# First layer and gram in plain float32, and ScalarE's chunk first in a tile, in a CIN tower on one Trainium2 core

## The chip, the cores and the metric

The kernel runs on one core of one Trainium2 chip. The metric is the time of one execution in device microseconds; the median of several runs is compared. Its engines are TensorE (PE; PEld is its weight load), VectorE (DVE), ScalarE (ACT), GpSimd (POOL) and SyncE (SP), whose queue issues most DMAs.

## The reference

For each of 1024 samples 40 rows of 16 numbers are gathered from 40 tables (e: 1024 x 40 x 16). Three layers of compressed interaction follow, each with 128 outputs, and then a small MLP:

```python
x = e
for k in (k0, k1, k2):                       # k0: 128 x 40 x 40, k1, k2: 128 x 128 x 40
    x = jnp.einsum('bhd,bmd,ohm->bod', x, e, k)
    outputs.append(jnp.sum(x, axis=-1))
z = jnp.concatenate(outputs, axis=1)         # 1024 x 384
h = jnp.concatenate([z, dense_ctx], axis=1)
h = jnp.maximum(h @ W_top1 + b_top1, 0.0)    # 512
h = jnp.maximum(h @ W_top2 + b_top2, 0.0)    # 256
y = h @ W_top3
```

Everything is float32.

## The kernel before, in words

**Groups, tiles, slots.** The 1024 samples go in 32 groups of 32. A group's 512 columns (sample and d) are four tiles (NT) of 128 columns. For a tile, the second layer is worked out as ten chunks (NC): chunk c holds four of the 40 rows m of x0, and TensorE makes y = x1 of the tile times k1 for these four m and all 128 outputs, 512 columns in one PSUM bank (`second_layer`, L422). So a group has 40 slots s = 10 j + c. Five banks (YB) go round: TensorE starts slot s only when slot s - 5 has been used. y then has to be multiplied by x0 of the tile (one number a partition and m) and summed over m.

**Who uses a chunk.** `KINDS` says it for the ten chunks of a tile. V: VectorE takes it (`add_chunk`, L714), multiplies and adds into accumulator 0; its first, chunk 0, is one multiplication that begins the sum. P and A: ScalarE multiplies it (`weight_chunk`, L579) into a slot of `sums`; P slots are added up by GpSimd into accumulator 1 (L358), A has a slot of its own. `sum_tile` (L736) reduces the three slots and four m, 1536 numbers for each of 128 outputs, to x2 of the tile, one tile later, behind chunk SUM_AT.

**Hi and lo parts.** TensorE multiplies float32r data in one pass of reduced precision. So operands are split: hi is a rounding, lo the rest, and three products hi x hi, lo x hi, hi x lo are added. The second layer does so throughout. In the first layer (`first_layer`, L395) x1 of the next group is the sum of seven products of `w0` with pairs of x0 (`pair_products`, L680); three of the seven (`SPLIT`) are done in hi/lo parts made by ScalarE (`round_pairs`) and VectorE (`low_pairs`), four in plain float32. A plain float32 matmul stands in the trace as two instructions.

**Gram.** The third layer needs only sums over d, so for each tile x2 is multiplied with a block diagonal of x0 (`gram_of_tile`, L439; three hi/lo products, 328 columns; `round_x2` on ScalarE and `low_x2` on VectorE make the parts). ScalarE copies the result (`keep_gram`). This is done two tiles later, behind chunk GRAM_AT. After every eighth group TensorE runs the third layer on the grams of 256 samples (L498) and the MLP, in the middle of a group.

**The next group.** While group g runs, VectorE multiplies the seven pairs of g + 1 behind its slots `PAIR_SLOTS`, with the copy xa that ScalarE makes behind `XA_SLOT`; TensorE's first layer follows behind `P_SLOTS`; x1 is split behind `X1_SLOTS_VEC` and `X1_SLOT_SCA`; x0 of g + 1 is transposed in tile 3 behind GRAM_AT and copied by `keep_x0t` (L569), also into hi and lo parts for the blocks.

**SP's queue,** in order, a group (`group_loads`, L264): ids; second half of the blocks (`load_blocks`, eight DMAs); the rows that GpSimd gathered for group g + 2 stored to memory (`store_rows`, six DMAs); x0 of g + 2 loaded (`load_x0`, L237: xa, seven windows, x), which waits for the transposes and the first layer of g + 1; first half of the blocks of g + 1. GpSimd's queue holds four adds a tile and ten gathers a group, four each in tiles 0 and 1.

All engines work in their own written order, and loops over pairs of groups (`all_pairs`) jump back at each pair.

Of the kernel before, what the change touches and what calls it, by code (L numbers as in the profile page):

```python
# [29 lines left out]
GN = GB * D  # L30
# [8 lines left out]
MC = 4  # L39
# [14 lines left out]
KINDS = "VPPVPVPPVA"  # L54
# [11 lines left out]
NSUM = 2 + KINDS.count("A")  # L66
# [30 lines left out]
def cin_tower(nc, ids, table_starts, tables, dense_t, k0_pairs, k0_swapped, k1_t, k2_t, w1_z, w1_dense, b1,  # L97
# [7 lines left out]
    with ExitStack() as ctx:  # L105
# [13 lines left out]
        w0_parts = sb("w0_parts", [PR, 2, len(SPLIT), O], f32r)  # L119
# [14 lines left out]
        split_hi, split_lo = sb("split_hi", [PR, len(SPLIT), GN], f32r), sb("split_lo", [PR, len(SPLIT), GN], f32r)  # L134
# [4 lines left out]
        x2 = sb("x2", [128, O])  # L139
        x2_hi, x2_lo = sb("x2_hi", [128, 2, O], f32r), sb("x2_lo", [128, 2, O], f32r)  # L140
        x0t_parts = sb("x0t_parts", [128, NT, 2, M], f32r)
        blocks = sb("blocks", [128, NT, 2, TB, M1], f32r)
# [31 lines left out]
        w0_hi_ready, w0_lo_ready = sem("w0_hi_ready"), sem("w0_lo_ready")  # L174
# [4 lines left out]
        split_hi_ready, split_lo_ready = sem("split_hi_ready"), sem("split_lo_ready")  # L179
# [3 lines left out]
        x0t_ready, x0t_hi_ready, x0t_lo_ready = sem("x0t_ready"), sem("x0t_hi_ready"), sem("x0t_lo_ready")  # L183
# [5 lines left out]
        x2_summed = sem("x2_summed")  # L189
        x2_hi_ready = sem("x2_hi_ready")  # L190
# [37 lines left out]
        def _(sp):  # L228
# [24 lines left out]
            def load_blocks(g, h):  # L253
# [22 lines left out]
            def group_loads(even, e, ids_later=True, later=True, next_group=True):  # L276
# [5 lines left out]
                load_blocks(g, 1)  # L282
# [3 lines left out]
                if next_group:  # L286
                    load_blocks(g + 1, 0)
# [23 lines left out]
            load_blocks(0, 0)  # L311
# [12 lines left out]
        def _(pool):  # L324
# [49 lines left out]
            nc.gpsimd.memset(blocks[:, :, :, :, :].rearrange("n j s b m -> n (j s b m)").bitcast(f32),  # L374
                             0.0).then_inc(blocks_zeroed, 1)
            pool.wait_ge(small_loaded, 32)
            pool.wait_ge(blocks_zeroed, 1)
            nc.gpsimd.tensor_copy(blocks[:, :, 0, :, M:M1],
# [15 lines left out]
        def _(pe):  # L394
            def first_layer(g, c, first=0, last=SPLIT[-1]):  # L395

                if c == first and after_first(g):
                    pe.wait_ge(z0_ready, g)
                if c in SPLIT:
                    n = SPLIT.index(c)  # L400
                    pe.wait_ge(split_hi_ready, g * len(SPLIT) + n + 1)
                    passes = [(w0_parts[:, 0, n], split_hi[:, n]), (w0_parts[:, 1, n], split_hi[:, n]),
                              (w0_parts[:, 0, n], split_lo[:, n])]
                else:
                    pe.wait_ge(pairs_ready, g * NP + c + 1)
                    passes = [(w0[:, c, :], pairs[:, c, :])]
                for i, (left, right) in enumerate(passes):
                    if i == 2:
                        pe.wait_ge(split_lo_ready, g * len(SPLIT) + SPLIT.index(c) + 1)
                    ins = nc.tensor.matmul(x1_ps[:, :], left, right, start=c == first and i == 0,  # L410
                                           stop=c == last and i == len(passes) - 1)
                if c == last:
# [26 lines left out]
            def gram_of_tile(g, j, x0t_used=True):  # L439
                k, p = g * NT + j, j % 2  # L440
                if j == 2 and x0t_used:
                    pe.wait_ge(x0t_hi_ready, g + 2)
# [87 lines left out]
            for c in (c for c in range(NP) if c not in SPLIT):  # L530
                first_layer(0, c)
            pe.wait_ge(w0_hi_ready, 1)
            pe.wait_ge(w0_lo_ready, 1)
            for c in SPLIT:
# [15 lines left out]
        def _(act):  # L550
# [11 lines left out]
            def round_pairs(g, n):  # L562

                act.wait_ge(pairs_ready, g * NP + SPLIT[n] + 1)
                nc.scalar.activation(split_hi[:, n], pairs[:, SPLIT[n], :], ACT.Copy).then_inc(split_hi_ready, 1)  # L565

# [289 lines left out]
```

## Time and profile before

| | |
|---|---|
| median of 3 runs | 1484.65 us (1484.4 to 1488.63) |
| span of the profiled execution | 1489.3 us |
| PE busy | 1344.3 us (90%) |
| DVE busy | 1216.4 us (82%) |
| ACT busy | 1009.5 us (68%) |
| POOL busy | 998.6 us (67%) |
| mean granted TensorE clock | 0.981 of 2.4 GHz |

Busy is the time in which an instruction of the engine was running. On TensorE the instructions overlap in the records, so a busy share there is more than its work. The span is that of one execution, and it lies 4.65 us above the median of the runs.

### The profile page before, as it was taken

What the parts mean: (1) busy time and instruction counts of PE and PEld (TensorE: products, weight loads), DVE (VectorE), ACT (ScalarE), POOL (GpSimd) and SP (SyncE); (2) the same over time, 40 slices, a digit from 0 to 9 for tenths busy, and PEclk for the clock granted to TensorE, in tenths of its full rate; (3) what the DMA queues carried; (4) which work ended last, traced back from release to release, by engine and by line L of the source; (5) the groups of instructions that cost most, each with busy time, mean ns of one, the idle gap of its engine ahead of it and who ended that gap; (6) DMA issues with size and microseconds to landing.
All of it is one profiled execution on the core that took longest, in us unless ns stands there. A gap on an engine that the chain in (4) does not pass through costs nothing.

```text
span 1489.3 us, 25581 instructions
## 1 busy us (share of the span) xinstructions
PE 1344.3 (90%) x5424; PEld 992.5 (67%) x5424; DVE 1216.4 (82%) x2403; ACT 1009.5 (68%) x3587; POOL 998.6 (67%) x870
## 2 busy tenths in 40 slices
PE   1899989989998999989799999898999999999989
PEld 0666666666776666666577666676667766666767
DVE  3699989989649998989746999898991999999980
ACT  2577777677547777777636777676772777777871
POOL 7677767777627786767644777776772677777550
PEclk9899999999999999999999999999999999999998
DMA  5622222212202222222201222222220222221100
GB/s 157 177 62 66 65 64 64 51 30 59 66 21 46 66 66 62 65 63 65 62 13 55 48 47 50 65 63 65 64 64 8 61 64 66 64 50 48 36 5 1
DMA packets 157085, 86.24 MB, mean 58 GB/s; under 512 B 119025, under 2 KB 124209, under 8 KB 156722
## 3 DMA queue, kind: packets, MB, share of 16 engines
q1 hardware_dynamic: 146642, 82.42, 19.7%
q0 software_dynamic: 10240, 2.64, 3.1%
q8 instruction: 31, 0.51, 0.1%
q14 instruction: 76, 0.62, 0.1%
q10 hardware_dynamic: 96, 0.05, 0.0%
HBM read 75.85 MB, written 3.94 MB: 54 GB/s over the span
## 4 chain that ended last, share of the span: by engine, by line
PE 34%; DVE 31%; issue 27%; SPq 2%; DVEq 2%; ACT 2%; DMA 1%; POOL 1%; ACTq 0%
DVE sums L730 15%; PE x_ps L410 7%; PE y_ps L433 6%; PE y_ps L437 5%; PE y_ps L434 5%; PE gram_ps L498 5%; DVE pairs L683 4%; DVE x L741 3%; DVE x_lo L747 3%; PE gram_ps L448 2%; DVE split_lo L688 2%; DVE sums L723 2%; ACT sums L589 1%; PE y_ps L492 1%; DVE z L705 1%
## 5 line engine op out<-in xcount | busy, mean ns | idle before, releaser
L589 ACT ACTIVATE sums<-y_ps,x0t 128x128 f32<-128x128 f32 x3072 | 856.2, 405 | 145.3 <-PE y_ps L437 140.6
L358 POOL TENSOR_TENSOR sums<-sums 128x512 f32<-128x512 f32 x512 | 670.6, 1310 | 386.0 <-ACT sums L589 367.1
L433 PE MATMUL y_ps<-k_hi,x_hi 128*128 128x512 f32 x1280 | 575.2, 449 | 27.1 <-ACT sums L589 13.5
L730 DVE SCALAR_TENSOR_TENSOR sums<-y_ps,x0t,sums 128x128 f32<-128x128 f32 x1536 | 430.3, 342 | 99.6 <-PE y_ps L437 96.1
L434 PE MATMUL y_ps<-k_lo,x_hi 128*128 128x512 f32 x1280 | 510.4, 399 | 0.0
L437 PE MATMUL y_ps<-k_hi,x_lo 128*128 128x512 f32 x1280 | 510.2, 399 | 0.0
L741 DVE TENSOR_REDUCE x<-sums 128x128 f32<-128x1536 f32 x128 | 371.5, 2902 | 0.2 <-ACT sums L589 0.2
L338 POOL DMA_INDIRECT rows<-in_tables,idx x320 | 319.1, 997 | 59.3 <-issue 29.2
L433 PEld LDWEIGHTS y_ps<-k_hi,x_hi 128*128 128x128 f32 x1280 | 243.2, 190 | 142.6 <-DVE sums L730 32.2
L434 PEld LDWEIGHTS y_ps<-k_lo,x_hi 128*128 128x128 f32 x1280 | 244.6, 191 | 74.5 <-issue 29.7
L437 PEld LDWEIGHTS y_ps<-k_hi,x_lo 128*128 128x128 f32 x1280 | 243.3, 190 | 57.9
L410 PE MATMUL x_ps<-pairs,w 120*128 120x512 f32 x256 | 140.2, 631 | 82.3 <-DVE pairs L683 80.2
L683 DVE TENSOR_TENSOR pairs<-pairs,xa_ps 120x512 f32<-120x512 f32 x224 | 151.2, 675 | 19.6 <-ACT xa_ps L560 12.9
L723 DVE TENSOR_TENSOR sums<-y_ps,x0t 128x512 f32<-128x512 f32 x128 | 87.1, 680 | 91.9 <-PE y_ps L437 86.8
L596 ACT ACTIVATE x_hi<-x 128x128 fp32r<-128x128 f32 x128 | 39.8, 311 | 147.6 <-DVE x L741 147.0
L410 PEld LDWEIGHTS x_ps<-pairs,w 120*128 120x128 f32 x256 | 45.3, 195 | 116.6 <-DVE pairs L683 81.0
L688 DVE TENSOR_TENSOR split_lo<-pairs,split_hi 120x512 fp32r<-120x512 f32 x96 | 108.4, 1131 | 0.0
L565 ACT ACTIVATE split_hi<-pairs 120x512 fp32r<-120x512 f32 x96 | 62.6, 653 | 48.5 <-DVE pairs L683 48.5
L747 DVE TENSOR_TENSOR x_lo<-x,x_hi 128x128 fp32r<-128x128 f32 x128 | 77.7, 607 | 0.4 <-ACT x_hi L596 0.4
L601 ACT ACTIVATE gram<-gram_ps 128x328 f32 (+1 forms) x128 | 64.1, 500 | 13.3 <-PE gram_ps L448 13.3
L498 PE MATMUL gram_ps<-gram,k_sb 128*128 128x256 f32 x320 | 72.1, 388 | 0.5 <-ACT gram L601 0.5
L498 PEld LDWEIGHTS gram_ps<-gram,k_sb 128*128 128x128 f32 x320 | 62.5, 196 | 9.8 <-ACT gram L601 0.9
(50 smaller groups left out, 624.2 us busy)
## 6 DMA issues: line engine op xcount, KB each, us to landing
pairs<-x_rows SPq DMA_DIRECT2D x224, 240.0 KB
blocks<-x0t_parts SPq DMA_DIRECT2D x512, 10.0 KB
xa<-x_rows SPq DMA_DIRECT2D x32, 240.0 KB
rows<-in_tables,idx POOLq DMA_INDIRECT x320
x_rows<-rows SPq DMA_DIRECT2D x192, 20.0 KB, 1.6
gram<-in_k_t SPq DMA_DIRECT2D x1, 2560.0 KB, 11.5
x<-x_rows SPq DMA_DIRECT2D x32, 80.0 KB
k_sb<-in_k_t SPq DMA_DIRECT2D x1, 2560.0 KB
```

The lines of the kernel that those rows point to most:

```text
L338: nc.gpsimd.indirect_dma_start(rows[:, e, k], None, tables, bass.IndirectOffsetOnAxis(ap=idx[:, e, k:k + 1], axis=0)).then_inc(gathered[e] ...
L358: nc.gpsimd.tensor_tensor(sums[:, p, 1], sums[:, p, 1], sums[:, p, place(s)], ALU.add).then_inc(terms_added, 1)
L410: ins = nc.tensor.matmul(x1_ps[:, :], left, right, start=c == first and i == 0, stop=c == last and i == len(passes) - 1)
L433: nc.tensor.matmul(ps[:, :], x1_hi[:, e, n], k1_hi[:, k], start=True, stop=False)
L434: nc.tensor.matmul(ps[:, :], x1_hi[:, e, n], k1_lo[:, k], start=False, stop=False)
L437: nc.tensor.matmul(ps[:, :], x1_lo[:, e, n], k1_hi[:, k], start=False, stop=True).then_inc(y_made, 1)
L498: ins = nc.tensor.matmul(zp, k2_sb[:, m, :], gram[:, m, :], start=m == 0, stop=m == M - 1)
L589: ins = nc.scalar.activation(weighted[:, o], y[:, o], ACT.Copy, scale=x0t[:, e, j, m:m + 1])
L683: nc.vector.tensor_tensor(pairs[:, c, :], pairs[:, c, :], xa_ps[0:PR, :], ALU.mult).then_inc(pairs_ready, 1)
L688: nc.vector.tensor_tensor(split_lo[:, n], pairs[:, SPLIT[n], :], split_hi[:, n].bitcast(f32), ALU.subtract).then_inc(split_lo_ready, 1)
L730: ins = nc.vector.scalar_tensor_tensor(acc[:, o], y[:, o], x0t[:, e, j, m:m + 1], acc[:, o], ALU.mult, ALU.add)
L741: nc.vector.tensor_reduce(x2[:, :], sums[:, j % 2, 0:NSUM].rearrange("n s (r o) -> n o (s r)", o=O), AX.X, ALU.add).then_inc(x2_summed, 1)
```

## The change

- The order of kinds in a tile becomes AVPPVPVPPV: ScalarE's own chunk is first and writes accumulator 0 itself; VectorE's first chunk waits for it and adds to it like the others (the one-instruction multiplication goes). Two slots are reduced instead of three.
- The first layer is seven plain float32 products; `round_pairs`, `low_pairs` and the parts of w0 go.
- The gram is one plain float32 product of x2 and blocks loaded straight from x0t; `round_x2`, `low_x2`, `low_x0t` and the second copy in `keep_x0t` go. x2 has two buffers, and the reduction waits for the gram of two tiles before.
- The slots of pair products, of xa, of the first layer, of the x1 split, of the reduction and of the gram are moved. At the third layer, ScalarE's MLP work follows its last chunk of the tile (`MLP_SCA`).

The core of the diff:

```diff
-KINDS = "VPPVPVPPVA"
+KINDS = "AVPPVPVPPV"
-NSUM = 2 + KINDS.count("A")
+NSUM = 2
@@ def place(s)
     if KINDS[c] == "A":
-        return 2 + KINDS[:c].count("A")
+        return 0
-PAIR_SLOTS = [3, 8, 10, 13, 18, 20, 25]
-XA_SLOT = 1
-SPLIT = [3, 4, 5]
-HI_SLOTS, LO_SLOTS = [16, 19, 22], [20, 23, 28]
-P_SLOTS = [9, 13, 17, 24, 28, 32, 30]
-X1_SLOTS_VEC, X1_SLOT_SCA = (33, 38), 36
+PAIR_SLOTS = [1, 4, 6, 9, 11, 14, 16]
+XA_SLOT = 2
+P_SLOTS = [7, 12, 15, 18, 22, 25, 28]
+X1_SLOTS_VEC, X1_SLOT_SCA = (31, 36), 32
-SUM_AT, LOW_AT, ROUND_AT = 5, 8, 7
-GRAM_AT = 4
+MLP_SCA = max(s for s in SCA if s < (MLP_TILE + 1) * NC)
+SUM_AT = 4
+GRAM_AT = 7
@@ load_blocks
-                    sp.wait_ge(x0t_hi_ready, g + 1)
-                    sp.wait_ge(x0t_lo_ready, g + 1)
+                    sp.wait_ge(x0t_ready, g + 1)
...
-                    sp.dma_start(blocks[n, j, :, b, 0:M].rearrange("n j s m -> n (j s) m").bitcast(f32),
-                                 x0t_parts[n, j].rearrange("n j s m -> n (j s) m").bitcast(f32)
-                                 ).then_inc(blocks_loaded[h], 16)
+                    sp.dma_start(blocks[n, j, b, 0:M], x0t[n, e, j, :]).then_inc(blocks_loaded[h], 16)
@@ first_layer
-                if c in SPLIT:
-                    n = SPLIT.index(c)
-                    pe.wait_ge(split_hi_ready, g * len(SPLIT) + n + 1)
-                    passes = [(w0_parts[:, 0, n], split_hi[:, n]), (w0_parts[:, 1, n], split_hi[:, n]),
-                              (w0_parts[:, 0, n], split_lo[:, n])]
...
+                pe.wait_ge(pairs_ready, g * NP + c + 1)
+                ins = nc.tensor.matmul(x1_ps[:, :], w0[:, c, :], pairs[:, c, :], start=c == 0, stop=c == NP - 1)
@@ gram_of_tile
-                for n, (left, part) in enumerate(((x2_hi, 0), (x2_hi, 1), (x2_lo, 0))):
-                    ins = nc.tensor.matmul(gram_ps[:, 0:TB * M1], left[:, p],
-                                           blocks[:, j, part].rearrange("n b m -> n (b m)"), start=n == 0, stop=n == 2)
+                ins = nc.tensor.matmul(gram_ps[:, 0:TB * M1], x2[:, p], blocks[:, j].rearrange("n b m -> n (b m)"),
+                                       start=True, stop=True)
@@ keep_x0t
-                    act.wait_ge(x0t_lo_ready, g)
+                    for h in range(2):
+                        act.wait_ge(blocks_loaded[h], g * (TB * 16) - TB * 16)
...
-                nc.scalar.activation(x0t_parts[:, :, 0], transposed, ACT.Copy).then_inc(x0t_hi_ready, 1)
@@ weight_chunk
-                    act.wait_ge(x2_summed, g * NT + j + FREE - 1)
+                    act.wait_ge(x2_ready, g * NT + j + FREE - 1)
@@ add_chunk
-                if c == 0:
-                    dve.wait_ge(x2_summed, g * NT + j + FREE - 1)
+                if i % KINDS.count("V") == 0:
+                    dve.wait_ge(y_used_sca, g * NS + SCA.index(slots_of("A", j)[0]) + 1 + FREE)
...
-                if c == 0:
-                    nc.vector.tensor_tensor(acc.rearrange("n (m o) -> n m o", m=MC),
-                                            y[:, :].rearrange("n (m o) -> n m o", m=MC),
-                                            x0t[:, e, j, 0:MC].unsqueeze(2).to_broadcast([128, MC, O]),
-                                            ALU.mult).then_inc(y_used_vec, 1)
-                    return
@@ sum_tile
-                dve.wait_ge(y_used_sca, g * NS + SCA.index(slots_of("A", j)[-1]) + 1 + FREE)
                 dve.wait_ge(terms_added, k * NA + NA)
-                dve.wait_ge(x2_ready, k + FREE)
-                nc.vector.tensor_reduce(x2[:, :], sums[:, j % 2, 0:NSUM].rearrange("n s (r o) -> n o (s r)", o=O),
-                                        AX.X, ALU.add).then_inc(x2_summed, 1)
+                dve.wait_ge(gram_made, k + FREE - 1)
+                nc.vector.tensor_reduce(x2[:, j % 2], sums[:, j % 2, 0:NSUM].rearrange("n s (r o) -> n o (s r)", o=O),
+                                        AX.X, ALU.add).then_inc(x2_ready, 1)
```

## Rows read from the trace of the kernel before

**Rows 1.** Window: us; busy PE, PEld, DVE, ACT, POOL; clock, DMA share, GB/s:
```profile
525.00:565.45 40.45, 37.47 (x155) 27.53 (x154) 37.72 (x76) 30.83 (x113) 30.97 (x27) 1.00 0.25 62
```

**Rows 2.** Chain of waits in that stretch: start us, us added to the time, what
```profile
540.50 0.45 PE gram_ps L448 x3
...
562.84 0.37 PE gram_ps L418 x4
...
563.63 0.23 PE y_ps L434
```

**Rows 3.** Timeline of TensorE: start us, us, line, operation, out<-in, count
```profile
542.89 1.02 PE L410 MATMUL x_ps<-pairs,w 120*128 120x512 f32 x2
...
544.45 0.40 PE L433 MATMUL y_ps<-k_hi,x_hi 128*128 128x512 f32 x1
```

**Rows 4.** Timeline of VectorE, the z reduction that runs once a group:
```profile
88.55 0.68 DVE L705 TENSOR_REDUCE z<-x_ps 128x32 f32<-128x512 f32 x1
...
529.32 0.68 DVE L705 TENSOR_REDUCE z<-x_ps 128x512 f32 x1
...
569.73 0.68 DVE L705 TENSOR_REDUCE z<-x_ps 128x512 f32 x1
...
613.79 0.67 DVE L705 TENSOR_REDUCE z<-x_ps 128x512 f32 x1
...
1415.57 0.67 DVE L705 TENSOR_REDUCE z<-x_ps 128x32 f32<-128x512 f32 x1
```

**Rows 5.** Waits: who waited for whom, us in total, times, longest:
```profile
PE x_ps L410 <- DVE pairs L683: 80.2, 38, 28.8
```

**Rows 6.** Behind a jump back: the chain's piece on ScalarE, and a window's clock:
```profile
569.49 3.18 issue
...
577.00:578.00 1.00, 1.00 (x4) 0.82 (x3) 1.00 (x1) 1.00 (x6) 0.86 (x2) 0.50 0.07 10
```

**Rows 7.** The third layer in the chain of the whole span:
```profile
394.87 17.27 PE gram_ps L498 x80
```

**Rows 8.** VectorE's groups (busy us, mean ns), and one chunk on VectorE and ScalarE (timeline):
```profile
L741 DVE TENSOR_REDUCE x<-sums 128x128 f32<-128x1536 f32 x128 | 371.5, 2902 | 0.2 <-ACT sums L589 0.2
L688 DVE TENSOR_TENSOR split_lo<-pairs,split_hi 120x512 fp32r<-120x512 f32 x96 | 108.4, 1131 | 0.0
L723 DVE TENSOR_TENSOR sums<-y_ps,x0t 128x512 f32<-128x512 f32 x128 | 87.1, 680 | 91.9 <-PE y_ps L437 86.8 <-issue 5.0
L747 DVE TENSOR_TENSOR x_lo<-x,x_hi 128x128 fp32r<-128x128 f32 x128 | 77.7, 607 | 0.4 <-ACT x_hi L596 0.4
...
545.57 1.11 DVE L730 SCALAR_TENSOR_TENSOR sums<-y_ps,x0t,sums 128x128 f32<-128x128 f32 x4
...
557.37 1.12 ACT L589 ACTIVATE sums<-y_ps,x0t 128x128 f32<-128x128 f32 x4
```

**Rows 9.** Timeline of GpSimd, gathers between adds in tiles 0 and 1:
```profile
542.88 0.95 POOL L338 DMA_INDIRECT rows<-in_tables,idx  x1 [0.16 <-POOL sums L358]
...
550.20 1.23 POOL L338 DMA_INDIRECT rows<-in_tables,idx  x1 [0.16 <-issue]
```

**Rows 10.** Timeline at the start: the second group's xa issued, copied, first pair product:
```profile
41.25 0.80 SPq L244 DMA_DIRECT2D xa<-x_rows  x1
...
45.19 0.60 ACT L560 ACTIVATE xa_ps<-xa 120x512 f32<-120x512 f32 x1 [0.84 <-DMA xa<-x_rows]
...
46.69 0.69 DVE L683 TENSOR_TENSOR pairs<-pairs,xa_ps 120x512 f32<-120x512 f32 x1 [0.96 <-DMA pairs<-x_rows]
```

**Rows 11.** Timeline of SP's queue in a plain group:
```profile
552.99 4.36 SPq L273 DMA_DIRECT2D x_rows<-rows  x6
563.24 0.90 SPq L244 DMA_DIRECT2D xa<-x_rows  x1
```

**Rows 12.** DMA issues: KB each, median us from issue to landing:
```profile
x_rows<-rows SPq DMA_DIRECT2D x192, 20.0 KB, 1.6
```

**Rows 13.** Timeline of TensorE in the first group, the first gram:
```profile
68.25 0.92 PE L448 MATMUL gram_ps<-blocks,x_hi 128*128 128x328 f32 x2 [5.90 <-DMA blocks<-x0t_parts]
```

More of the change, by code:

```diff
@@ L138, in cin_tower @@
         sums = sb("sums", [128, 2, NSUM + NA, MC * O])
[L139 to L142, printed above, removed]
+        x2 = sb("x2", [128, 2, O])
+        blocks = sb("blocks", [128, NT, TB, M1])
         gram = sb("gram", [O, M1, QB])
@@ L394, in _, with first_layer @@
         def _(pe):
-            def first_layer(g, c, first=0, last=SPLIT[-1]):
-                if c == first and after_first(g):
+            def first_layer(g, c):
+                if c == 0 and after_first(g):
                     pe.wait_ge(z0_ready, g)
-                if c in SPLIT:
-                    n = SPLIT.index(c)
-                    pe.wait_ge(split_hi_ready, g * len(SPLIT) + n + 1)
-                    passes = [(w0_parts[:, 0, n], split_hi[:, n]), (w0_parts[:, 1, n], split_hi[:, n]),
-                              (w0_parts[:, 0, n], split_lo[:, n])]
[L404 to L412, printed above, removed]
+                pe.wait_ge(pairs_ready, g * NP + c + 1)
+                ins = nc.tensor.matmul(x1_ps[:, :], w0[:, c, :], pairs[:, c, :], start=c == 0, stop=c == NP - 1)
+                if c == NP - 1:
                     ins.then_inc(x1_made, 1)
@@ L529, in _ @@
             pe.wait_ge(w0_ready, 1)
[L530 to L534, printed above, removed]
+            for c in range(NP):
                 first_layer(0, c)
@@ L570, in keep_x0t @@
                     act.wait_ge(y_used_vec, g * NV - NV + FREE)
-                    act.wait_ge(x0t_lo_ready, g)
+                    for h in range(2):
+                        act.wait_ge(blocks_loaded[h], g * (TB * 16) - TB * 16)
                 transposed = gram_ps[:, X0T_AT:X0T_AT + NT * M].rearrange("n (j m) -> n j m", j=NT)
                 nc.scalar.activation(x0t[:, e], transposed, ACT.Copy).then_inc(x0t_ready, 1)
-                if after_first(g):
-                    for h in range(2):
-                        act.wait_ge(blocks_loaded[h], g * (TB * 16))
-                nc.scalar.activation(x0t_parts[:, :, 0], transposed, ACT.Copy).then_inc(x0t_hi_ready, 1)
             def weight_chunk(g, e, s):
@@ L613, in group @@
                         keep_xa(g + 1)
-                    if more and s in HI_SLOTS:
-                        round_pairs(g + 1, HI_SLOTS.index(s))
                     if c == GRAM_AT:
@@ L624, in group @@
                             keep_x0t(g + 1, 1 - e)
-                    if c == ROUND_AT:
-                        if j > 0:
-                            round_x2(g, j - 1)
-                        elif after_first(g):
-                            round_x2(g - 1, NT - 1)
                     if more and s == X1_SLOT_SCA:
                         round_x1(g + 1, 1 - e)
-                    if mlp is not None and s == (MLP_TILE + 1) * NC - 1:
+                    if mlp is not None and s == MLP_SCA:
                         run_mlp(mlp)
@@ L666, in _ @@
             keep_xa(0)
-            for n in range(len(SPLIT)):
-                round_pairs(0, n)
             keep_x0t(0, 0)
@@ L706, in split_x1_rest @@
                                         AX.X, ALU.add).then_inc(z0_ready, 1)
-            def low_x0t(g, e):
-                dve.wait_ge(x0t_hi_ready, g + 1)
-                nc.vector.tensor_tensor(x0t_parts[:, :, 1], x0t[:, e], x0t_parts[:, :, 0].bitcast(f32),
-                                        ALU.subtract).then_inc(x0t_lo_ready, 1)
             def add_chunk(g, e, s):
@@ L758, in group @@
                         sum_tile(*last_tile)
-                    if c == LOW_AT and (j > 0 or after_first(g)):
-                        low_x2(*last_tile)
                     if more and s in PAIR_SLOTS:
                         pair_products(g + 1, PAIR_SLOTS.index(s))
-                    if more and s in LO_SLOTS:
-                        low_pairs(g + 1, LO_SLOTS.index(s))
                     if more and s == X1_SLOTS_VEC[0]:
@@ L768, in group @@
                         split_x1_rest(g + 1, 1 - e)
-                if more:
-                    low_x0t(g + 1, 1 - e)
             def pair(g, i, mlp=None):
@@ L774, in pair @@
                 group(g + 1, 1)
-            for free in (y_used_vec, x2_summed, x2_ready):
+            for free in (y_used_vec, x2_ready):
                 dve.sem_inc(free, FREE)
@@ L789, in _ @@
                 pair_products(0, c)
-            for n in range(len(SPLIT)):
-                low_pairs(0, n)
             split_x1_tile(0, 0)
```

49 lines of the change are left out of this document (8 added, 41 removed).

## The prediction

> **What bounds the kernel now.** I read the busy time of one plain group first, then the chain of waits and TensorE's order of work for what it really needs, then the start times of an instruction that runs once a group, and last the waits and VectorE's groups of instructions. In a stretch as long as one group (40.45 us) VectorE is busy 37.72 us, TensorE 37.47, GpSimd 30.97 and ScalarE 30.83 [rows 1]. Two engines look full, but TensorE's busy time is inflated, because its matmuls overlap in the records. What TensorE really needs is read from the chain of waits, where a piece is only what was added to the time: a hi/lo matmul of 512 columns adds 0.23 us, so a chunk of three adds 0.70; the three hi/lo matmuls of a first-layer correction have the same shape and add the same; the three of the gram 0.45; the four transposes 0.37 [rows 2]. A plain float32 product of the first layer, which is two instructions, is seen from its start at 542.89 to the start of the second chunk after it at 544.45: 1.56 us, less one chunk of 0.70, is 0.86 [rows 3]. So a group now needs 40 x 0.70 + 4 x 0.86 + 3 x 0.70 + 4 x 0.45 + 0.37 + about 0.2 for a restart behind the transposes = 35.9 us, and it takes 40.4 (529.32 to 569.73) [rows 4]. TensorE idles 4.5 us a group; VectorE idles 2.7. VectorE bounds the plain groups, and TensorE waits for it: 80.2 us in 38 waits of the first layer for pair products alone, 28.8 of them once at the start [rows 5].
>
> How the span is made up: from the first group's z reduction at 88.55 to the last at 1415.57 are 1327.0 us for 30 groups [rows 4]. A plain one takes 40.4; one behind the jump back of an inner loop takes 44.06 (569.73 to 613.79) [rows 4], and there are 6 of these (three inner loop runs with two jumps back each), because ScalarE stands still for 3.18 us behind the jump [rows 6]. 30 x 40.4 + 6 x 3.6 = 1234; the other 93 us are three runs of the third layer and MLP, 31 us each.
>
> **TensorE after the change.** All seven first-layer products are float32: 7 x 0.86 = 6.02 instead of 5.54. The gram becomes one float32 product of 328 columns. Its price is not in the trace; the nearest row is the third layer, 80 instructions of 256 columns in 17.27 us [rows 7], 0.216 each or 0.843 ns a column. Two instructions of 328 columns are then 0.55 us (the same figure gives 0.863 for 512 columns, as [rows 3] does). Bounds: 0.45, as now, and 0.86, as for 512 columns. I take 0.55, because cost by columns fits both rows. Sum: 28.0 + 6.02 + 4 x 0.55 + 0.57 = 36.8 us, 0.9 more than now. The change adds work to TensorE and pays for itself only if VectorE bounds.
>
> The Trainium skill speaks against this part: FP8 and Floating Point Precision, section TensorE Precision Notes, says that true FP32 takes four passes through the array. Four passes instead of three would be 0.93 us for a product and 0.60 for a gram, 37.5 us in all; the rows show 0.86, a little better than that rule, since a float32 half adds 0.216 a pass where a hi/lo matmul adds 0.233.
>
> **VectorE after.** It loses three subtractions of 1.13 us, four of 0.61 and four first chunks of 0.68 [rows 8]: 3.4 + 2.4 + 2.7 = 8.5 us. A tile has still four V chunks, but each is now four multiply-adds: 4 x 1.11 = 4.4 us come back [rows 8]. The reduction reads two slots instead of three, 1024 elements instead of 1536. Not in the trace; bounds are 2.90 (nothing saved, if it cost by its 128 outputs) and 1.36 (twice the 0.68 that the z reduction takes for 512 elements in a row [rows 4]); by elements it is 2.90 x 2/3 = 1.93 us. I take 1.95, since the same access pattern with a shorter inner count is the nearest, and save 3.8 a group. Net -7.9: VectorE 30 us of work where TensorE has 36.8. Even with nothing saved in the reduction it is 33.6.
> SBUF — State Buffer in the Trainium skill (its note on cachelines) says that each access that goes to a new 16-byte line pays a penalty; the reduction steps 512 bytes at each element, so by it the cost goes by elements and is 1.93 us. No run here shows it yet.
>
> **ScalarE and GpSimd.** ScalarE loses eight small roundings a group and the second copy of the transposed x0; its six chunks a tile stay. GpSimd keeps 16 adds and 10 gathers. In tiles 0 and 1 one add and one gather take 2.44 us (three steps from 542.88 to 550.20) [rows 9]: 9.8 us a tile, beside TensorE's 37.2 / 4 = 9.3; tiles 2 and 3 have slack.
>
> **What is moved, and what each move leaves waiting.** Count from T, the end of the transposes. They move from slot 34 to slot 37 of a group, and SP waits for them to load the next-but-one x0 (xa, seven windows, x). The users move forward: xa from ScalarE's slot 1 to 2, the first pair product from VectorE's slot 3 to 1. Eight slots between load and use become four. At the start, xa was issued at 41.25, its copy started at 45.19 having waited for it, and the first product at 46.69 [rows 10]: 3.9 and 5.4 us. In steady state SP issues xa at 563.24 [rows 11], just as the transposes, 0.37 us from 562.84 [rows 2], end. So xa is there at T + 4.1, the first window at T + 5.5. ScalarE, at 1.1 us a chunk [rows 8], ends its chunk of slot 2 at T + 4.65, copies xa to T + 5.25; VectorE, which ends slot 1 at T + 4.4, stands until T + 5.3 to 5.5 and multiplies until T + 6.1. TensorE wants the first pair at T + 7.1 (38 to 47 are ten chunks): hidden, with 1.0 us to spare. Then VectorE does slot 4, the reduction, a pair (0.69 [rows 10]) and slot 6 and ends at T + 10.8; TensorE wants that bank for slot 11 at T + 10.6. That is the tightest place; I put 0.4 us of stall a group there. All other first-layer products lie at least two of VectorE's chunks behind their pair, so the 80 us of waits go. VectorE's first chunk now waits for ScalarE's A chunk (0.4 us later than it could start); queued behind are only the pair and slot 4, counted above. The block loads read x0t itself, half the bytes; they start three slots later and have until slot 27, 27 us away. The reduction waits for the gram two tiles back, made seven slots before. In SP's queue the row stores (4.4 us, from 552.99 [rows 11]) come before the x0 load. GpSimd's first add of a tile now waits for slot 3 instead of 2: it starts at T + 6.3, and eight steps of 2.44 end at T + 25.8. Then 1.6 us pass until the stores start (the last gather's instruction ends at 550.20 + 1.23 [rows 9]), and 4.4 for issuing and 1.6 for landing [rows 12] give T + 33.4. SP needs them at T + 36.8: 3.4 us to spare.
>
> **Sum.** A plain group: 36.8 + 0.4 = 37.2 us, bounds 36.8 and 39. The jump back: ScalarE's 3.18 us stay; TensorE runs up to five banks ahead, but VectorE now waits behind ScalarE too, and I walk the same slots with the pause: 2.5 us, plus 0.5 for the clock, which falls to 0.50 (1.2 GHz) behind such a pause [rows 6] and is now on the path; 3.0 taken, bounds 1 and 4.5. MLP: TensorE's own, kept at 31. 30 x 37.2 + 6 x 3.0 + 93 = 1227 against 1327: -100. The start: three first-layer corrections go, but TensorE waits 5.90 us for the first blocks, landing at 68.2 [rows 13]; xa of the next group lands as before. What counts is what is left in group 0 when the blocks land: slot 27 is done then, not 24, and VectorE has no arrears: -5. The last group and the end: one more group's gain and a shorter last reduction: -4, of which a rounding and a subtraction of 0.61 [rows 8] are sure. -109 in all: span 1489.3 becomes 1380. The runs' median, 1484.65, lies 4.6 below the profiled span, so 1376; rounded to 1378, since no allowance is in it for pauses that I did not see.
>
> **The rivals.**
> (1) VectorE or ScalarE still paces. For: VectorE's tile 0 holds four chunks, the reduction and four pairs, 4.4 + 1.95 + 2.8 = 9.1 us beside TensorE's 7.0 + 0.86 + 0.55 = 8.4, now with a wait for xa in front; before, 2.7 us a group were lost beside its work. Against: 30 us of work in 37. If the loss is 2.2 us a group instead of 0.4: +1.8 x 30 = 54: 1432.
> (2) No stall at all and jumps at 1 us: -0.4 x 30 - 2 x 6 = -24: 1354.
> (3) Slower: the ring of gather, store, x0 load, first pair, GpSimd's next adds. One turn takes 33.4 us; it is slack until 36.8. Every us beyond costs 30 us in all, and it is slower than before once the turn exceeds 40.4, that is 7 us longer, 0.9 for each of the eight add-and-gather steps. At 42 us a group: 1378 + 4.8 x 30 = 1522. Against: adds and gathers don't change, and VectorE puts less load beside them.
> (4) The change does not relieve VectorE where TensorE waits (the waits for pairs only move to slot 7): time within 0.3% of before, 1485.
> (5) Float32 costs 4/3 of three hi/lo matmuls everywhere: 37.5 + 0.4 a group, +0.7 x 30 = 21: 1399. Against: the product's 0.86 [rows 3], 1.23 times. This is what the Trainium skill's rule on four passes would give.
>
> **How the numbers follow.** Forecast 1378 (1362 to 1405): 0.62. Rival 1: 0.18. Rival 2: 0.10. Rival 3: 0.05. Rival 4: 0.03. Rival 5: 0.02. The range leaves out rivals 3 and 4 and the far ends of the others: 1350 to 1435. About 0.3% (4.5 us) is what a measurement of this kernel can tell from no change: faster 0.92 (forecast and rivals 1, 2, 5), same 0.03, slower 0.05.
>
> **What the new profile would show.** z reductions 37.2 us apart in plain groups; the reduction near 1.95 us; TensorE's float32 gram adding 0.55 and product 0.86; waits of the first layer for pairs almost gone; VectorE near 30 us a group with idle time put down to TensorE. Wrong if VectorE stands long for xa, if TensorE waits for VectorE at slot 11, or if SP's wait for the transposes turns into one for row stores.

## The result, and the profile after

| | before | after |
|---|---|---|
| median of the runs | 1486.64 us | 1364.34 us (1359.85 to 1370.37) |
| span of the profiled execution | 1489.3 us | 1362.8 us |
| DVE busy | 1216.4 us | 987.4 us |
| mean granted TensorE clock | 0.981 | 0.997 |

The ratio is 0.917, with a 95% interval of 0.9137 to 0.9203. (The median of before is that of its runs beside after.)

The page of after: span, busy time, and the chain that ended last, by engine.

```profile
span 1362.8 us, 24456 instructions
...
PE 1311.4 (96%) x5200; PEld 958.0 (70%) x5200; DVE 987.4 (72%) x2530; ACT 945.0 (69%) x3330; POOL 979.9 (72%) x870
...
PE 74%; DMA 9%; DVE 6%; issue 5%; POOL 2%; SPq 2%; ACT 1%; DVEq 0%; ACTq 0%
```

TensorE now makes up three quarters of the chain. In before the chain was PE 34%, DVE 31% and issue 27%. One plain group of after, in the columns of [rows 1]:

```profile
522.74:560.16 37.42, 37.00 (x148) 26.92 (x147) 30.59 (x80) 28.94 (x105) 30.42 (x29) 1.00 0.26 63
```

VectorE has 30.59 us of work in 37.42 and TensorE is busy but for 0.42 us. The z reduction that runs once a group, in the timeline of VectorE (line 643 in after), answers to [rows 4]:

```profile
80.17 0.67 DVE L643 TENSOR_REDUCE z<-x_ps 128x32 f32<-128x512 f32 x1
...
192.88 0.68 DVE L643 TENSOR_REDUCE z<-x_ps 128x512 f32 x1
230.26 0.67 DVE L643 TENSOR_REDUCE z<-x_ps 128x512 f32 x1
...
522.74 0.68 DVE L643 TENSOR_REDUCE z<-x_ps 128x512 f32 x1
...
560.16 0.68 DVE L643 TENSOR_REDUCE z<-x_ps 128x512 f32 x1
...
1297.13 0.68 DVE L643 TENSOR_REDUCE z<-x_ps 128x32 f32<-128x512 f32 x1
```

The span can be cut at the first and the last of these. Start: 88.55 to 80.17, -8.4 us. Thirty groups: 1327.0 to 1217.0, -110.0. End: 73.7 to 65.7, -8.1. A plain group takes 37.4 us where it took 40.4. A group behind an inner jump back, 192.88 to 230.26, takes 37.38 where it took 44.06: there is no pause any more.

Pieces of the chain in the plain group from 522.74, answering to [rows 2, 3], in order of time (start us, us added):

```profile
522.31 4.75 DMA pairs<-x_rows
...
532.39 0.50 PE y_ps L409
...
534.04 0.86 PE x_ps L387 x2
...
539.26 0.55 PE gram_ps L423 x2
...
558.32 0.38 PE gram_ps L394 x4
```

The float32 product adds 0.86 us, the float32 gram 0.55, the transposes 0.38. The one matmul that adds 0.50 instead of 0.23 is that of slot 11, in TensorE's timeline:

```profile
532.39 0.50 PE L409 MATMUL y_ps<-k_hi,x_hi 128*128 128x512 f32 x1 [0.42 <-DVE sums L657]
```

It stood 0.42 us for VectorE, and it adds 0.27 us more than others do: the first matmul behind a stop is dearer, so the stop costs 0.69 in all. This is the only stop of that group. Ahead of it VectorE stood for the pair rows:

```profile
527.08 0.69 DVE L627 TENSOR_TENSOR pairs<-pairs,xa_ps 120x512 f32<-120x512 f32 x1 [1.07 <-DMA pairs<-x_rows]
```

VectorE's groups of instructions, in the columns of [rows 8], and the waits, in those of [rows 5]:

```profile
L667 DVE TENSOR_REDUCE x<-sums 128x128 f32<-128x1024 f32 x128 | 253.0, 1976 | 1.0 <-DVE sums L657 1.0
```

```profile
PE x_ps L387 <- DVE pairs L627: 32.4, 2, 29.0
PE y_ps L409 <- DVE sums L657: 12.8, 22, 1.0
...
DVE pairs L627 <- DMA pairs<-x_rows: 39.2, 31, 4.8
```

Of the 80.2 us in 38 waits for pairs [rows 5], 32.4 in two are left, 29.0 of them the one at the start. Grown are TensorE's waits for VectorE at a chunk, 12.8 us in 22 with 1.0 us as the longest, where before had 8.0 in 33 and 0.3, and VectorE's wait for the load of the pair rows, 39.2 us where before had 6.8.

The start and the end. TensorE's timeline in after's first groups, and a window in the columns of [rows 1]:

```profile
47.28 2.05 PE L387 MATMUL x_ps<-pairs,w 120*128 120x512 f32 x2 [3.36 <-DVE pairs L627]
...
69.18 0.71 PE L423 MATMUL gram_ps<-blocks,x 128*128 128x328 f32 x2
```

```profile
48.00:52.00 4.00, 4.00 (x9) 2.64 (x8) 2.40 (x8) 1.37 (x5) 3.80 (x4) 0.50 0.84 257
```

The first gram no longer waits for its blocks, where it waited 5.90 us [rows 13]. A wait of 3.36 us for the first pair of the second group is new, and the granted clock falls behind it to 0.50, that is 1.2 GHz. The end, first in before (a stop in TensorE's timeline, then a window) and then in after:

```profile
1447.55 0.89 PE L448 MATMUL gram_ps<-blocks,x_hi 128*128 128x328 f32 x2 [2.59 <-DVE x_lo L747]
```

```profile
1447.00:1464.00 17.00, 15.92 (x33) 9.44 (x34) 3.46 (x4) 1.74 (x6) 0.14 (x1) 0.50 0.00 0
```

```profile
1328.00:1345.00 17.00, 15.72 (x64) 11.40 (x65) 2.58 (x4) 0.84 (x2) 1.50 (x2) 1.00 0.00 1
```

In before TensorE stood 2.59 us for the subtraction that makes x_lo, and the 17 us behind it, with the last grams, the first MLP products and the start of the third layer, ran at half clock. That subtraction is gone in after, and the same stretch ran at full clock: 64 matmuls in 17 us instead of 33.

### The profile page after: what moved, and what is told of

The parts are those of the page before. It is cut to its first block, busy times and chain, and to the rows that moved or that the text cites. A ratio compares the mean times of both kernels' runs of the same rounds, so it can differ in the third digit from the quotient of the medians.

```text
span 1362.8 us, 24456 instructions
## 1 busy us (share of the span) xinstructions
PE 1311.4 (96%) x5200; PEld 958.0 (70%) x5200; DVE 987.4 (72%) x2530; ACT 945.0 (69%) x3330; POOL 979.9 (72%) x870
## 4 chain that ended last, share of the span: by engine, by line
PE 74%; DMA 9%; DVE 6%; issue 5%; POOL 2%; SPq 2%; ACT 1%; DVEq 0%; ACTq 0%
PE y_ps L409 17%; PE y_ps L410 16%; PE y_ps L413 16%; PE x_ps L387 12%; DMA pairs<-x_rows 8%; PE gram_ps L473 5%; DVE sums L657 4%; PE gram_ps L423 4%; POOL rows L326 2%; SPq L235 1%; DVE pairs L627 1%; DMA xa<-x_rows 1%; PE gram_ps L394 1%; PE y_ps L467 1%; PE y_ps L466 1%
## 5 line engine op out<-in xcount | busy, mean ns | idle before, releaser
L552 ACT ACTIVATE sums<-y_ps,x0t 128x128 f32<-128x128 f32 x3072 | 866.7, 389 | 256.9 <-PE y_ps L413 252.1
L657 DVE SCALAR_TENSOR_TENSOR sums<-y_ps,x0t,sums 128x128 f32<-128x128 f32 x2048 | 575.5, 344 | 278.6 <-ACT sums L552 156.4
L409 PE MATMUL y_ps<-k_hi,x_hi 128*128 128x512 f32 x1280 | 617.1, 482 | 15.0 <-DVE sums L657 12.8
L387 PE MATMUL x_ps<-pairs,w 120*128 120x512 f32 x448 | 231.3, 599 | 32.5 <-DVE pairs L627 32.4
L667 DVE TENSOR_REDUCE x<-sums 128x128 f32<-128x1024 f32 x128 | 253.0, 1976 | 1.0 <-DVE sums L657 1.0
L627 DVE TENSOR_TENSOR pairs<-pairs,xa_ps 120x512 f32<-120x512 f32 x224 | 153.2, 684 | 43.0 <-DMA pairs<-x_rows 39.2
L387 PEld LDWEIGHTS x_ps<-pairs,w 120*128 120x128 f32 x448 | 85.3, 192 | 58.8 <-issue 34.3
L423 PE MATMUL gram_ps<-blocks,x 128*128 128x328 f32 x256 | 91.5, 439 | 0.0
L423 PEld LDWEIGHTS gram_ps<-blocks,x 128*128 128x128 f32 x256 | 48.2, 189 | 11.6 <-issue 0.3
L631 DVE TENSOR_TENSOR x_lo<-x_ps,x_hi 128x128 fp32r<-128x128 f32 x64 | 26.7, 418 | 1.7 <-ACT x_hi L525 0.6
L531 ACT ACTIVATE xa_ps<-xa 120x512 f32<-120x512 f32 x32 | 19.8, 619 | 9.4 <-DMA xa<-x_rows 9.4
```

The lines of the kernel that those rows point to most:

```text
L387: ins = nc.tensor.matmul(x1_ps[:, :], w0[:, c, :], pairs[:, c, :], start=c == 0, stop=c == NP - 1)
L409: nc.tensor.matmul(ps[:, :], x1_hi[:, e, n], k1_hi[:, k], start=True, stop=False)
L423: ins = nc.tensor.matmul(gram_ps[:, 0:TB * M1], x2[:, p], blocks[:, j].rearrange("n b m -> n (b m)"), start=True, stop=True)
L552: ins = nc.scalar.activation(weighted[:, o], y[:, o], ACT.Copy, scale=x0t[:, e, j, m:m + 1])
L627: nc.vector.tensor_tensor(pairs[:, c, :], pairs[:, c, :], xa_ps[0:PR, :], ALU.mult).then_inc(pairs_ready, 1)
L657: ins = nc.vector.scalar_tensor_tensor(acc[:, o], y[:, o], x0t[:, e, j, m:m + 1], acc[:, o], ALU.mult, ALU.add)
```

## The experiments

Theory: TensorE's own work now sets the plain group, with one stop of 0.4 us at slot 11; VectorE has room except ahead of that slot. The gain came because the float32 parts took VectorE off the path. Rivals: VectorE still paces; or the gain came from the moved slots or from ScalarE's chunk first, and float32 gave little.

**Does TensorE bound?** Each gram matmul of after is issued twice.

```diff
-                ins = nc.tensor.matmul(gram_ps[:, 0:TB * M1], x2[:, p], ...)
+                for _ in range(2):
+                    ins = nc.tensor.matmul(gram_ps[:, 0:TB * M1], x2[:, p], ...)
```

> The changed kernel with each float32 gram product issued twice, the second over the first; the output is the same. It adds 0.55 us a tile to TensorE alone, 2.2 us a group, 70 us in 32 groups. Theory (TensorE bounds the changed kernel, as the prediction says): the time rises by 60 to 70 us, to 1424 to 1436. Rival (VectorE or ScalarE still paces, and TensorE has room): at most 15 us more, under 1380.

Measured: 1423.29 us, +59, one short of the band that was expected. A plain group and its gram in the chain:

```profile
461.83:500.66 38.83, 38.83 (x155) 28.39 (x154) 30.54 (x81) 29.50 (x103) 30.34 (x29) 1.00 0.25 62
```

```profile
467.98 1.10 PE gram_ps L424 x4
```

Four times 0.55 us more of work, 2.2 in all, brings a group to 38.83 here (38.8 to 39.5 in the run); less 2.2 that is 36.6, TensorE's own work without a stop. TensorE is busy all of it: the stop at slot 11 is swallowed, since TensorE reaches that slot later (0.8 us of waits for VectorE at a chunk in the whole run, where after has 12.8). That is why less than 70 us came. TensorE bounds.

**Does VectorE have room, and where?** One more reduction a group (nobody reads its result), made by VectorE once in tile 2, far from slot 11, and once in tile 0, ahead of it.

```diff
+                if j == 1:        # in the other kernel: j == 3, done in tile 0 of the next group
+                    dve.wait_ge(x2_ready, k + FREE)
+                    nc.vector.tensor_reduce(x2_again[:, :], ...)
```

> The changed kernel with one more reduction of VectorE a group, that of tile 1 done twice, which falls into tile 2, where VectorE has no pair products; the output is the same. VectorE gets 1.98 us a group more, 63 us in all. Theory (VectorE has room, and only its tight places count): at most 8 us more, 1364 to 1373. Rival (VectorE still paces a group): 55 to 65 us more, 1420 to 1430.

> As the run before, but the reduction done twice is that of tile 3, which falls into tile 0 of the next group, ahead of slot 6, the place where the prediction found TensorE waiting for VectorE at slot 11 (0.42 us in the profile). The same 1.98 us a group. Theory (place decides, the banks are used up there): TensorE waits 1.9 to 2.1 us more a group, 55 to 66 us more, 1420 to 1430. Rival (VectorE's room takes it up anywhere): under 10 us more, as in the run before.

Measured: 1365.59 us (+1.3) in tile 2, and 1465.75 (+101) in tile 0. The first is as expected: 2 us more of VectorE's work a group cost nothing. The second has the expected direction and a size that no one expected. Its cause stands in TensorE's timeline at slot 11 and in the windows around it and of the whole group:

```profile
610.01 0.79 PE L410 MATMUL y_ps<-k_hi,x_hi 128*128 128x512 f32 x1 [2.72 <-DVE sums L658]
610.61 0.63 PE L411 MATMUL y_ps<-k_lo,x_hi 128*128 128x512 f32 x1
```

```profile
609.00:613.00 4.00, 2.98 (x7) 2.41 (x8) 4.00 (x14) 0.61 (x4) 3.66 (x4) 0.57 0.09 10
598.06:639.12 41.06, 38.34 (x148) 27.92 (x147) 32.46 (x81) 29.02 (x105) 30.42 (x29) 0.96 0.23 57
```

TensorE stood 2.72 us, the clock fell to half behind it, and the group took 41.06 us. Part of that is a longer wait. The price of the clock alone stands between two groups of the same run with nearly the same wait:

```profile
570.30 0.50 PE L410 MATMUL y_ps<-k_hi,x_hi 128*128 128x512 f32 x1 [1.99 <-DVE sums L658]
847.76 0.50 PE L410 MATMUL y_ps<-k_hi,x_hi 128*128 128x512 f32 x1 [1.97 <-DVE sums L658]
```

```profile
559.08:598.06 38.98, 36.99 (x148) 26.89 (x147) 32.46 (x81) 29.00 (x105) 30.39 (x29) 1.00 0.24 60
836.54:877.14 40.60, 38.63 (x148) 27.75 (x147) 32.46 (x81) 29.01 (x105) 30.41 (x29) 0.96 0.23 58
```

The first kept its clock and took 38.98, +1.6 against after, as the theory had it; the second lost it for some 3 us and took 40.60, +3.2. So the clock behind the wait doubled the price of the wait. Three of the 27 plain groups kept their clock. The mean clock of this run is 0.964.

**Is the stop at slot 11 paid, and does the load matter?** Two orders of VectorE's pair products in after (the second expectation calls them adds). The first takes the one away from ahead of slot 6, whose bank TensorE wants for slot 11. The second leaves a product there, against the words of its expectation, but has none behind slot 1, so that VectorE hardly stands for the load.

```diff
-PAIR_SLOTS = [1, 4, 6, 9, 11, 14, 16]
+PAIR_SLOTS = [1, 6, 9, 11, 14, 16, 19]
```

```diff
-PAIR_SLOTS = [1, 4, 6, 9, 11, 14, 16]
+PAIR_SLOTS = [4, 6, 9, 11, 14, 16, 19]
-P_SLOTS = [7, 12, 15, 18, 22, 25, 28]
+P_SLOTS = [9, 12, 15, 18, 22, 25, 28]
```

> The changed kernel with VectorE's second to seventh pair products one of its slots later: behind 1, 6, 9, 11, 14, 16, 19 instead of 1, 4, 6, 9, 11, 14, 16. Slot 6 is then ready 0.6 us earlier. Theory (the stall of 0.42 us and the restart behind it at slot 11 are due to VectorE's order there): 0.4 to 0.55 us less a group, 12 to 17 us less, 1347 to 1353. Rival (the stall moves to another slot or to the first layer): within 4 us of the changed kernel, 1360 to 1368.

> After with the seven adds of pairs at slots 4, 6, 9, 11, 14, 16, 19 (was 1, 4, 6, 9, 11, 14, 16), and the first layer's products behind them at 9, 12, 15, 18, 22, 25, 28: the first add comes three slots later, so that VectorE no longer stands 1.1 us for the load of the pair rows. It tells whether that wait (39 us in all in the profile of after) is paid. Theory (it is hidden, TensorE sets the pace, and what counts is that no add lies right ahead of the chunk of slot 11): the same as the order with the adds behind slot 6, 1346 to 1358 us, groups of 36.7 to 36.9. Rival (the wait is paid through VectorE): a further 15 to 30 us below that order, 1320 to 1337.

Measured: 1351.62 us (ratio to before 0.9093, 0.9062 to 0.9123) and 1348.72 (0.9072, 0.9039 to 0.9105). Both are below after, and they can't be told from each other. The window of a plain group in the second, and its wait for the load:

```profile
475.98:512.74 36.76, 36.76 (x148) 26.96 (x147) 30.73 (x80) 28.83 (x105) 30.42 (x29) 1.00 0.26 65
```

```profile
DVE pairs L627 <- DMA pairs<-x_rows: 9.1, 8, 3.4
```

TensorE has no idle time in the group: 36.76 us, where the prediction summed 36.8 for its work alone. The first order has 36.74. VectorE's wait for the load is 39.2 us in after, 38.5 in the first order and 9.1 in the second, and between the two orders that gives back nothing that can be measured: there it is hidden. In after it isn't: the chain of the group there runs from the load over VectorE's pair, slot 4, the reduction, a second pair and slot 6 to TensorE's stop. One product less, or the wait less, ahead of slot 6 is enough to end the stop. The stop was paid, 0.42 us and 0.27 for the start behind it, a group. These two orders beat both kernels.

**Which part brought the gain?** From the side of before: only the first layer in float32, only the gram, both; old order of kinds and old slots in all three. From the side of after: only ScalarE's chunk last again (three slots reduced, slots fitted to it). The core of each edit:

```diff
 # first layer only, in before
-                if c in SPLIT:
...
+                pe.wait_ge(pairs_ready, g * NP + c + 1)
+                ins = nc.tensor.matmul(x1_ps[:, :], w0[:, c, :], pairs[:, c, :], start=c == first, stop=c == last)
 # gram only, in before
-                for n, (left, part) in enumerate(((x2_hi, 0), (x2_hi, 1), (x2_lo, 0))):
...
+                ins = nc.tensor.matmul(gram_ps[:, 0:TB * M1], x2[:, p], blocks[:, j].rearrange("n b m -> n (b m)"), ...)
 # chunk last, in after
-KINDS = "AVPPVPVPPV"
+KINDS = "VPPVPVPPVA"
-PAIR_SLOTS = [1, 4, 6, 9, 11, 14, 16]
+PAIR_SLOTS = [3, 5, 8, 10, 13, 15, 18]
```

> The kernel before with only the first layer in plain float32 (no rounding and subtraction of pairs); slots, order of kinds and gram stay. VectorE loses 3 x 1.13 = 3.4 us a group, TensorE gets 0.48 more (36.4). Theory (VectorE paces the kernel before, so what it loses is gained until TensorE's 36.4 is met): 2 to 3.4 us less a group, 1380 to 1425. Rival (the parts gain little, the gain is in the order and the slots): at most 20 us less, over 1465.

> The kernel before with only the gram in plain float32, x2 in two buffers, blocks loaded from x0t itself; slots, order of kinds and the first layer stay. VectorE loses 4 x 0.61 + 0.31 = 2.7 us a group, TensorE gets 0.4 more. Theory: 1.5 to 2.7 us less a group, 1400 to 1440. Rival (little in the parts): over 1465.

> The kernel before with the first layer and the gram in plain float32, but the order of kinds (ScalarE's own chunk last, three slots reduced) and the slots as before. VectorE has 37.7 - 6.1 = 31.6 us a group, TensorE 36.8. Theory: TensorE bounds, 37.0 to 38.5 a group, 1360 to 1410; what is left to the changed kernel is at most 45 us. Rival (without the other order VectorE's long reduction of 2.9 us still stops TensorE each tile): 1420 to 1450.

> The changed kernel with the old order of kinds: VectorE's multiplication first, ScalarE's own chunk last and in a slot of its own, three slots reduced (2.9 us); pair products behind 3, 5, 8, 10, 13, 15, 18, the other moved slots as near as the kinds allow. VectorE has 2.1 us a group more than in the changed kernel, 32.7. Theory (room enough): within 15 us of the changed kernel, 1355 to 1380. Rival (the shorter reduction is what frees TensorE): 25 us more or beyond, over 1390.

| | median us | ratio to before (95%) | plain group us |
|---|---|---|---|
| first layer only | 1423.84 | 0.956 (0.947 to 0.9649) | 38.26 |
| gram only | 1429.56 | 0.9598 (0.9552 to 0.9644) | 39.6 |
| both | 1395.09 | 0.9367 (0.9335 to 0.9398) | 37.81 |
| after, chunk last | 1365.26 | 0.9166 (0.9083 to 0.9249) | 37.12 |

All four times lie within what the theory expected, gram only by luck: its plain group is 0.8 us shorter (40.4 to 39.6) where 1.5 to 2.7 were expected, and the pauses behind the jumps, which no one expected to go, made up for it. Against before in the same comparison (1489.29) the float32 parts gain 65 and 60 us one by one, and 94 together instead of 125. They don't add up for two reasons. A plain group gains 2.2 us by the one, 0.8 by the other and 2.6 by both, since the path runs into TensorE's own work. And the pauses, six of some 3.6 us, go with either part, all or all but one (see below), so that the sum counts them twice. Chunk last with the new slots equals after, so the order of kinds bought nothing that shows in the time. The rest of the gain, some 30 us from both (1395) to chunk last (1365), is the moved slots, which were not tried one by one. TensorE's timeline shows where; first in gram only, then in both, one group each:

```profile
841.63 0.51 PE L402 MATMUL x_ps<-split_lo,w_parts 120*128 120x512 f32 x1 [0.60 <-DVE split_lo L664]
848.75 1.13 PE L402 MATMUL x_ps<-pairs,w 120*128 120x512 f32 x2 [1.71 <-DVE pairs L659]
```

```profile
802.79 0.50 PE L408 MATMUL y_ps<-k_hi,x_hi 128*128 128x512 f32 x1 [0.23 <-DVE sums L662]
828.87 1.13 PE L386 MATMUL x_ps<-pairs,w 120*128 120x512 f32 x2 [0.28 <-DVE pairs L626]
```

With the old slots the first layer still stops for VectorE's pairs. The wait is 1.71 us with the subtractions of the first layer kept and 0.28 without; with the slots of after it is gone from plain groups. The first z reduction also comes at 88.83 in both and at 80.83 in chunk last, 8 us that are the slots' as well: with both and the gram behind chunk 4 the first gram still waits 4.1 us for its blocks, in chunk last, with the gram behind chunk 7, 0.4. In these two profiles the slots give 8 us at the start and 0.7 us in each of 27 groups.

Equal times of after and chunk last hide two differences. Chunk last takes 0.3 us less a plain group, since TensorE hardly stops for VectorE at a chunk in it (1.0 us in 5 waits beside one long one, where after has 12.8 in 22). It loses as much again in the group behind the one jump of the outer loop, with the third layer in it: 78.70 us where after takes 70.13. A window of 8 us, 7 us into that group, in chunk last and then in after, and between them the long wait of TensorE and that of VectorE in chunk last:

```profile
679.00:687.00 8.00, 5.67 (x12) 4.15 (x13) 6.29 (x12) 3.24 (x12) 4.98 (x6) 0.50 0.29 87
```

```profile
681.33 0.80 PE L409 MATMUL y_ps<-k_hi,x_hi 128*128 128x512 f32 x1 [6.19 <-DVE sums L656]
680.59 0.69 DVE L656 TENSOR_TENSOR sums<-y_ps,x0t 128x512 f32<-128x512 f32 x1 [7.16 <-issue]
```

```profile
680.00:688.00 8.00, 8.00 (x31) 5.54 (x30) 8.00 (x20) 6.22 (x23) 7.48 (x7) 1.00 0.29 87
```

In chunk last TensorE stood 6.19 us for VectorE's first chunk, VectorE stood 7.16 us for nothing that the profile shows, and the clock was at half behind it; in after it was not. The five kernels with the old order of kinds, before among them, have one such wait of VectorE each, of 2.3 to 8.1 us, and none of the seven with the new order has one above 0.5. The order was not changed by itself, so that it does this is not shown.

**Where did the pause behind the jump back go?** The inner loops jump back seven times; before has the pause behind six of them. It is absent not only in after: in gram only the groups behind the inner jumps take as long as the others, and in first layer only six of the seven do. There the seventh, in the last loop, where before has no pause, takes 43.80 us instead of 38.26. These have 3427 and 3490 instructions on ScalarE, before 3587, after 3330. So after was given twelve small ScalarE copies a group, which nobody reads: 3714.

```diff
+        spare = sb("spare", [128, NT * 3, 8])
...
+                    if c in (3, 5, 8):
+                        nc.scalar.activation(spare[:, j * 3 + (3, 5, 8).index(c)], k1_hi[:, 0:8].bitcast(f32), ACT.Copy)
```

> After with twelve small ScalarE copies (128x8) a group that nobody reads, three in every tile behind chunks 3, 5 and 8: ScalarE's program of the loop body grows from 104 to 116 instructions a group, more than the 112 of before (3587 and 3330 instructions in all against 3714 now). It tells apart why the pauses of some 3 us behind the inner jump backs, six in the profile of before, are missing in after. Theory (they hang on the length of ScalarE's program in the loop): pauses of 2.5 us and more come back in the groups that begin behind jump backs, these last 39.5 to 41 us against 37.4, and the time is 1378 to 1395 us. Rival (not the length: they were lost because ScalarE is no longer what the others wait for): no group beyond 38.5 us, and the time within 8 us of after, 1356 to 1372. A cost of the copies by themselves, if ScalarE had no room, would show in every group alike, not in six.

Measured: 1374.69 us (0.9241, 0.9203 to 0.9278), about 10 above after, between the two bands. Two z reductions around a jump back, the two around the next group, and the piece of the chain behind the first:

```profile
521.31 0.67 DVE L647 TENSOR_REDUCE z<-x_ps 128x512 f32 x1
...
560.73 0.67 DVE L647 TENSOR_REDUCE z<-x_ps 128x512 f32 x1
...
598.11 0.67 DVE L647 TENSOR_REDUCE z<-x_ps 128x512 f32 x1
```

```profile
522.43 2.04 issue
```

The group behind the jump takes 39.42 us, the next 37.38. The pause is back at four of the six places where before had it (39.42, 39.50, 39.61 and 40.41 us), and not at the two of the first run of the loop (37.27, 37.43). Those four add some 9 us, the difference. The plain groups did not grow, so the copies cost nothing themselves. The theory holds in kind: more instructions of ScalarE in the loop brought the pause back. The size was expected too high, 2 us on ScalarE instead of 2.5 and four places instead of six. But the number of instructions is not the whole of it, since first layer only has fewer than before and a pause on ScalarE behind the last loop's jump, where before has none:

```profile
1223.69 3.29 issue
```

The profiles also list what the DMA queues moved, instructions among it. In the first 20 us of a group behind an inner jump, in before (from 569.73), in the run with the copies (from 521.31) and in first layer only (from 1223.93), where there is a pause:

```profile
q14 instruction: 3, 0.02, 0.4%
q14 instruction: 3, 0.02, 0.5%
q14 instruction: 3, 0.02, 0.3%
```

The same 20 us in after (from 522.74), and those behind a jump without a pause in the run with the copies (from 266.24), have no such row. In the twelve profiles of this case there are 84 groups behind inner jumps; the eleven with a pause have three or four packets of that queue in their first 20 us, the other 73 none or one. So the pause comes where instructions are loaded behind the jump. The Trainium skill has a mechanism that fits: Runtime: NRT & Kernel Launch, section Instruction fetch mechanics, states that an engine holds only two blocks of its program, and that a taken branch to a target outside them has to fetch it first. These packets agree with it. Whose program they hold the profile does not say, and what it is in a body, beside its length, that decides whether it has to be loaded again no run here shows.

## Why the prediction was right, point by point

- **What bounds.** Right. That TensorE bounds after, the doubled gram and the reduction in tile 2 show from both sides. That VectorE held TensorE up in before, the two float32 parts show: each adds to TensorE's work, takes from VectorE's, and shortens the group. It is not VectorE's sum that counts, though: the gram alone takes 2.7 us from VectorE and gives 0.8, since TensorE still stops for the pairs.
- **Price of float32.** Right to the hundredth: product 0.86, gram 0.55. The estimate from the four passes of the Trainium skill (FP8 and Floating Point Precision, TensorE Precision Notes), each at the 0.233 us of a hi/lo matmul, was 0.93 and 0.60. Four passes of 0.215 would give just the 0.86 that was measured, so the trace does not speak against their number, only against that price of one.
- **VectorE.** 30 us forecast, 30.59 measured. The reduction takes 1976 ns (1.95 taken). It had not been in the trace before, and the bound at which nothing is saved, 2.90, is excluded. The cost goes by elements, 1.93 us for two thirds of them. The trace agrees with the note on cachelines in the Trainium skill's SBUF — State Buffer, that each access that goes to a new line pays a penalty, as the prediction read it.
- **The tightest place.** Right: slot 11, 0.42 us against 0.4. Mis-sized is what follows it, since the start of TensorE behind a stop, 0.27 us, was not in the sum: 37.4 a group instead of 37.2, +6 us. Not every group stops: the profile has 22 such waits in 32 groups.
- **The load.** The pair was expected at T + 5.3 to 5.5, T being the end of the transposes, which SP's issue of xa at 521.30 follows; VectorE began it at T + 5.8 (527.08 less 521.3). That wait is part of what makes VectorE late for slot 11. The first of the two orders shows that it is hidden once slot 11 is relieved.
- **The ring of stores and loads.** SP's queue answers to [rows 11]:

```profile
521.30 0.90 SPq L235 DMA_DIRECT2D xa<-x_rows  x1
...
549.06 2.91 SPq L261 DMA_DIRECT2D x_rows<-rows  x6
558.85 0.91 SPq L235 DMA_DIRECT2D xa<-x_rows  x1
```

Issued to 551.97, and 1.6 us for landing [rows 12], the rows are there at T + 32.3; forecast was T + 33.4. The load goes out at T + 37.5, so the slower rival was 5 us away.
- **The jump back.** Wrong. The step that failed is "ScalarE's 3.18 us stay". The pause was taken for a fixed price of the jump; it is none here, and six times 3.0 us, 18 in all, were expected too much. It goes with instructions being loaded behind the jump, and twelve more of them a group on ScalarE brought four of six pauses back.
- **The start and the end.** Mis-sized: -8.4 instead of -5, -8.1 instead of -4. At the start the blocks' wait of 5.90 us went with the later gram, against the forecast that TensorE would go on waiting, and the fall of the clock behind the new 3.36 us took some back. The three corrections that go, which the forecast named first, are not enough for it: both float32 parts with the old slots leave the first z reduction at 88.83, where before has 88.55. At the end before ran 17 us at half clock behind a stop of 2.59 us and after did not; the sum had only the instructions' own share.
- **The sum.** Thirty groups came to -110 where -100 was forecast: -18 for the jumps, +6 for plain groups, +2 for the three groups with the MLP. Start and end add -7.5, and the profiled span is 17 us below the 1380 of the sum. The time, 1364, lies 14 us below the forecast and 2 above the low end of its range: that it is inside owes something to errors that cancelled. Rival 2 (1354) is nearer, having the jumps about right and the stop wrong.

## What to carry to other kernels

A change that adds work to one engine pays if the engine that waits for it is really the later one: sum what each engine adds to the chain, not its busy share, and look at each meeting point, since the same 2 us on VectorE cost nothing in one tile and 100 us in another. A wait on TensorE's path must be priced with what follows it, the start behind it and, where it is long, a stretch at half clock. A pause that an engine shows behind a loop's jump is no fixed price: ask of every edit of the loop body whether it comes or goes, and look in the profile for instructions loaded behind the jump.

## What the runs showed of the hardware that was not expected

- A pause of 2 to 3.3 us on ScalarE behind an inner jump back goes with instructions being loaded there: the eleven groups with one have three or four packets of the instruction queue q14 in their first 20 us, the 73 without have at most one. With 3587 instructions of ScalarE in the program it stood behind six of seven jumps, with 3714 behind four, with 3490 behind one (another than these), with 3427 and 3330 behind none.
- The same 2 us of VectorE's work ahead of slot 11 cost 1.6 us in a group that kept its clock (38.98 against 37.4) and 3.2 in one with an equal wait whose clock fell behind it (40.60): behind a wait of 1.97 us it fell, behind one of 1.99 it did not.
- A TensorE that had just stopped for 0.42 us adds 0.27 us to its next matmul, although the clock stays at 1.00.
